# FFN remainders packed four to three, skip term on TensorE, three x slots, six half products on VectorE

## The diff under test

The 344 hidden columns of an expert were tiles of 128, 128 and 88. Now the remainders of four experts, each filled with zeros to 96, make three tiles of 128, which the second, third and fourth expert of a group carry as their tile 0; four experts have 11 tiles in place of 12. The up product of such a tile comes in four pieces of 32 columns, each with the scaled input of its own expert, of which two are now kept. TensorE opens y_ps with a product of xc with a diagonal matrix of Dp, and VectorE's skip-term operation is gone. The gated output overwrites z; z is copied only once the product with Wblk of the phase before is done. x has three slots in place of four. VectorE takes six halves by C per phase, not five, so GpSimd ten and not eleven. The tables of ticks are replaced, and so is the order of the work. The three FFN weights are loaded in three transfers in place of five. Cut to its core:

```diff
-FT = [(0, 128), (128, 128), (256, 88)]
-NFT = len(FT)
+PACK, PIECE = 4, 32
+NFT, GT = 3, 11
...
-CORE = {"exp": -10, "scan": -1, "dbu": -3, "dve_prod": 0, "pool_prod": 21, "sum": 30, "y0": 87, "y1": 8}
-PREP = {"dc1": 79, "dc0": 65, "sq": -15, "ms": -10, "rms": -10, "xn": 2, "xp0": 15, "conv0": 17, "xp1": 25, "conv1": 25,
-        "silu_xc": 27, "z0": 35, "zc0": 27, "z1": 44, "zc1": 43, "silu_z": 59, "wx": 41, "dbc": 40, "rows": 4, "dt0": 48,
-        "sp0": 48, "delta0": 55, "du0": 59, "dt1": 75, "sp1": 72, "delta1": 79, "du1": 82, "dd0": 49, "dd1": 86, "bc": 52}
-NEAR = {"dc1": 98, "dc0": 84, "sq": 14, "ms": 25, "rms": 24, "xn": 27, "xp0": 45, "conv0": 42, "xp1": 47, "conv1": 53,
-        "silu_xc": 59, "z0": 69, "zc0": 60, "z1": 72, "zc1": 67, "silu_z": 91, "wx": 76, "dbc": 75, "rows": 48, "dt0": 77,
-        "sp0": 77, "delta0": 84, "du0": 84, "dt1": 84, "sp1": 86, "delta1": 93, "du1": 101, "dd0": 71, "dd1": 109, "bc": 55}
-POST = {"x1": 8, "wblk": 83, "h": 91, "attn": 105, "x2": 105}
-POST_NEAR = {"x1": -65, "wblk": 17, "h": 14, "attn": 35, "x2": 56}
-FFN_AT = {"gb": 5, "xs": 2, "g0": 5, "g1": 10, "g2": 10, "burst": 5, "u0": 10, "u1": 17, "u2": 21, "hh0": 13, "hh1": 16,
-          "hh2": 21, "down": 28}
-START = {"load": -130, "bn": -60, "nb": -44, "xtok": -54, "xt": -38, "xT": -47, "lg": -32, "lg_sb": -35, "mx": -32,
-         "mi": -28, "gap": -17, "we": -31, "eq": -27, "den": -17, "inv": -27, "comb": -13, "ct": -12, "gates": -19}
-END = {"yt": 21, "xo": 32, "bn": 41, "nb": 62, "xtok": 61, "ht": 84, "h": 74, "store": 133, "acc": 10}
+CORE = {"exp": -10, "scan": -1, "dbu": -12, "dve_prod": 1, "pool_prod": 12, "sum": 30, "y0": 88, "y1": 8}
+PREP = {"dc1": 83, "dc0": 60, "sq": -20, "ms": -6, "rms": -10, "xn": -4, "xp0": 17, "conv0": 16, "xp1": 25, "conv1": 23,
+        "silu_xc": 27, "z0": 105, "zc0": 97, "z1": 114, "zc1": 106, "silu_z": 123, "wx": 46, "dbc": 38, "rows": 32, "dt0": 48,
+        "sp0": 52, "delta0": 57, "du0": 60, "dt1": 77, "sp1": 71, "delta1": 76, "du1": 79, "dd0": 63, "dd1": 135, "bc": 98}
+NEAR = {"dc1": 97, "dc0": 84, "sq": 14, "ms": 28, "rms": 24, "xn": 33, "xp0": 48, "conv0": 48, "xp1": 56, "conv1": 55,
+        "silu_xc": 59, "z0": 115, "zc0": 98, "z1": 116, "zc1": 105, "silu_z": 123, "wx": 68, "dbc": 62, "rows": 44, "dt0": 82,
+        "sp0": 74, "delta0": 79, "du0": 79, "dt1": 86, "sp1": 86, "delta1": 90, "du1": 91, "dd0": 100, "dd1": 146, "bc": 85}
+POST = {"x1": 35, "wblk": 92, "h": 91, "attn": 110, "x2": 105}
+POST_NEAR = {"x1": -69, "wblk": 18, "h": 13, "attn": 29, "x2": 40}
+FFN_AT = {"gb": 7, "xs": 3, "g0": 5, "g1": 9, "g2": 9, "burst": 5, "u0": 13, "u1": 18, "u2": 26, "hh0": 14, "hh1": 15,
+          "hh2": 21, "down": 32}
+START = {"load": -96, "bn": -59, "nb": -53, "xtok": -46, "xt": -29, "xT": -39, "lg": -29, "lg_sb": -34, "mx": -33,
+         "mi": -31, "gap": -32, "we": -30, "eq": -24, "den": -32, "inv": -27, "comb": -24, "ct": -10, "gates": -24}
+END = {"yt": 27, "xo": 33, "bn": 47, "nb": 60, "xtok": 67, "ht": 89, "h": 76, "store": 90, "acc": 4}
...
-DVE_UNITS = (0, 2, 3, 5, 6)
+DVE_UNITS = (0, 1, 3, 5, 6, 7)
...
+    if kind == 2:
+        return 1 + (n + 1) % 2
+    return 1 if n in (1, 3) else 0
+
+
+def before_in_slot(n):
+
+    return n - 2 if n in (2, 3, 4) else n - 1 if n > 4 else None
+
+
+def tiles_of(e):
+
+    return range(0 if e % PACK else 1, NFT)
+
+
+def tiles_until(x):
+
+    return GT * (x // PACK) + max(0, NFT * (x % PACK) - 1)
+
+
+def tile_number(x, ft):
+
+    return tiles_until(x) + (ft if x % PACK else ft - 1)
+
+
+def owner(e, c):
+
+    return e - e % PACK + (4 * (e % PACK - 1) + c) // 3
 
 
 def job_bank(x, job):
 
-    return "ab"[(7 * x + job) % 2]
+    return "ab"[(2 * tiles_until(x) + x + job) % 2]
+
+
+def g_job(x, ft):
+
+    return 1 + tile_number(x, ft) - tiles_until(x)
+
+
+def u_job(x, ft):
+
+    return len(tiles_of(x)) + g_job(x, ft)
...
+                    if j == 0:
+                        pe.wait_ge(xc_ready, 2 * k + b + 1)
+                        pe.matmul(y_ps[:, :], ddiag_sb[:, PHASE[w][1], b, :], xc_sb[:, w % 2, b, :],
+                                  start=True, stop=False).then_inc(y_skip, 1)
                     for c in range(NG):
                         g = HALVES * k + 2 * u + c // 2
                         last = pe.matmul(y_ps[SEL * c:SEL * (c + 1), :], sel_sum[:, :], work[:, g % RING, c % 2, :],
-                                         start=(j == 0), stop=(j == NJ - 1))
+                                         start=False, stop=(j == NJ - 1))
                     last.then_inc(summed, 1)
...
-                        ps = fill(job_bank(E * f + e, 4 + ft), hh_ready, NFT * (E * f + e) + ft + 1)
-                        pe.wait_ge(xs_ready, E * f + e + 1)
-                        pe.matmul(ps[0:fn, :], wu_sb[:, e, f0:f0 + fn], xs_sb[:, :], start=True, stop=True).then_inc(u_full, 1)
+                        x = E * f + e
+                        ps = fill(job_bank(x, u_job(x, ft)), hh_ready, tile_number(x, ft) + 1)
+                        pe.wait_ge(xs_ready, x + 1)
+                        if ft == 0:
+                            for c in range(NG):
+                                last = pe.matmul(ps[PIECE * c:PIECE * (c + 1), :],
+                                                 wu_sb[:, tile_number(e, ft), PIECE * c:PIECE * (c + 1)],
+                                                 xs_sb[:, owner(e, c) % 2, :], start=True, stop=True)
+                            last.then_inc(u_full, 1)
+                        else:
+                            pe.matmul(ps[:, :], wu_sb[:, tile_number(e, ft), :], xs_sb[:, e % 2, :], start=True, stop=True).then_inc(u_full, 1)
...
+                    for ft in tiles_of(e):
+                        pe.wait_ge(hh_ready, tile_number(E * f + e, ft) + 1)
+                        last = pe.matmul(d_ps[:, :], wd_sb[:, tile_number(e, ft), :], sg_sb[:, ft, :], start=(tile_number(e, ft) == 0),
...
-                            act.wait_ge(y_gated, 2 * (before - 1) + b + 1)
+                            act.wait_ge(wblk_full, before)
...
+                            act.activation(ddiag_sb[:, l, b, :], ident[:, :], ACT.Copy, scale=dp_sb[:, l, b:b + 1]).then_inc(aprep, 1)
...
-                    dve.scalar_tensor_tensor(y_ps[:, :], xc_sb[:, par, b, :], dp_sb[:, l, b:b + 1], y_ps[:, :],
-                                             ALU.mult, ALU.add).then_inc(y_skip, 1)
-                    dve.wait_ge(y_skip, 2 * k + b + 1)
                     dve.wait_ge(zs_ready, 2 * k + b + 1)
-                    if k > 0:
-                        dve.wait_ge(wblk_full, k)
-                    dve.tensor_tensor(y_sb[:, b, :], zs_sb[:, par, b, :], y_ps[:, :], ALU.mult).then_inc(y_gated, 1)
+                    dve.tensor_tensor(zs_sb[:, par, b, :], zs_sb[:, par, b, :], y_ps[:, :], ALU.mult).then_inc(y_gated, 1)
...
-                    if xn > 0:
-                        dve.wait_ge(u_full, NFT * xn)
-                    dve.tensor_tensor(xs_sb[:, :], xT_sb[:, f % 2, :], ps_of[job_bank(xn, 0)][:, :], ALU.mult).then_inc(xs_ready, 1)
-                for ft, (f0, fn) in enumerate(FT):
-                    if at := EXPERT_OF.get(t - FFN_AT[f"hh{ft}"]):
-                        f, e = at
-                        n = NFT * (E * f + e) + ft
+                    if xn > 1:
+                        dve.wait_ge(u_full, tile_number(xn - 1, 1))
+                    dve.tensor_tensor(xs_sb[:, e % 2, :], xT_sb[:, f % 2, :], ps_of[job_bank(xn, 0)][:, :], ALU.mult).then_inc(xs_ready, 1)
...
+        rows = a if name == "Wd" else a.transpose(0, 2, 1)
+        tiles = []
+        for e in range(0, E, PACK):
+            rest = np.zeros((PACK, 3 * PIECE, rows.shape[2]), rows.dtype)
+            rest[:, :F - 256] = rows[e:e + PACK, 256:]
+            rest = rest.reshape(3, 128, -1)
+            for i in range(PACK):
+                tiles += [rest[i - 1]] * (i > 0) + [rows[e + i, 0:128], rows[e + i, 128:256]]
+        return np.stack(tiles).transpose((1, 0, 2) if name == "Wd" else (2, 0, 1))
```

More of the change, by code:

```diff
@@ L161, in x_slot @@
 def x_slot(kind, n):
-    return XSLOTS * (kind - 1) + n % XSLOTS
-def job_bank(x, job):
-    return "ab"[(7 * x + job) % 2]
+    if kind == 2:
[11 more added lines that the diff above has]
+    return e - e % PACK + (4 * (e % PACK - 1) + c) // 3
+def job_bank(x, job):
+    return "ab"[(2 * tiles_until(x) + x + job) % 2]
[3 more added lines that the diff above has]
+    return len(tiles_of(x)) + g_job(x, ft)
 def build(nc, x, norm_w, Win, conv_w, conv_b, conv_rows, Wx, Wdt, bdt, A_log, Dp, Wblk, Wout, bout,
@@ L180, in signal @@
             return ctx.enter_context(nc.semaphore(name))
-        wg_sb = sb("wg_sb", [128, E, F])
-        wu_sb = sb("wu_sb", [128, E, F])
-        wd_sb = sb("wd_sb", [128, E, NFT, D])
+        wg_sb = sb("wg_sb", [128, E // PACK * GT, 128])
+        wu_sb = sb("wu_sb", [128, E // PACK * GT, 128])
+        wd_sb = sb("wd_sb", [128, E // PACK * GT, D])
```

(97 more changed lines are left out.)

## What the kernel has to compute

```python
def ffn(x):                               # E, F = 8, 344, top 2 of 8, all experts computed
    combine = softmax_over_top2(x @ Ws + bs)          # [tokens, E], zero outside the top 2
    g, u = x @ Wg, x @ Wu                             # [tokens, E, F]
    return sum_e(((silu(g) * u) @ Wd) * combine)

def mamba_block(x):                       # D_INNER = 256, D_STATE = 16, K_CONV = 4
    xp, z = split(rmsnorm(x) @ Win)
    xc = silu(causal_depthwise_conv(xp) + conv_b)
    dt, Bm, Cm = split(xc @ Wx)
    delta = softplus(dt @ Wdt + bdt)
    # over t: h = exp(delta*A)*h + (delta*xc)*B ;  y = sum_n h*C
    y = selective_scan(xc, delta, A, Bm, Cm) + xc * Dp
    return x + (y * silu(z)) @ Wblk

x = x + 0.5 * ffn(layernorm(x))
x = x + (4 x mamba_block)(layernorm(x)) @ Wout + bout
x = x + 0.5 * ffn(layernorm(x))
```

## Where the time went without the edit

| | before |
|---|---|
| time, median of three runs | 4566.4 us |
| profiled execution, span | 4554.2 us |
| TensorE busy | 3939.2 us (86%) |
| VectorE busy | 4047.9 us (89%) |
| ScalarE busy | 3342.2 us (73%) |
| GpSimd busy | 4093.5 us (90%) |

### One profiled run, no edit

One profiled execution on the slowest core, in us unless ns is written; L12 is line 12 of the kernel. 1 busy time (PEld: TensorE's weight loads), 2 busy tenths in 40 slices (PEclk: granted clock), 3 DMA queues, 4 the chain that ended last, 5 costly groups with the idle time before them and its releaser, 6 DMA issues.

```text
span 4554.2 us, 48397 instructions
## 1 busy us (share of the span) xinstructions
PE 3939.2 (86%) x11712; PEld 1280.3 (28%) x11712; DVE 4047.9 (89%) x5505; ACT 3342.2 (73%) x5047; POOL 4093.5 (90%) x1804
## 2 busy tenths in 40 slices
PE   7886777998999999899998999999899989678769
PEld 2221222232322323232232323223232323122223
DVE  2668898999999999999999999999999999889963
ACT  4566776777777777777778777777777777667734
POOL 0559999999999999999999999999999999999960
PEclk9897887999999999999999999999999999789969
DMA  2233544354434444544454445444444554444410
GB/s 72 61 78 95 115 106 98 85 118 110 97 87 112 107 93 99 114 104 96 98 112 96 97 101 119 95 97 101 112 92 89 117 113 91 101 99 95 99 41 5
DMA packets 154562, 434.46 MB, mean 95 GB/s; under 512 B 16429, under 2 KB 53230, under 8 KB 153903
## 3 DMA queue, kind: packets, MB, share of 16 engines
q1 hardware_dynamic: 154287, 431.36, 41.4%
HBM read 150.28 MB, written 12.58 MB: 36 GB/s over the span
## 4 chain that ended last, share of the span: by engine, by line
POOL 41%; issue 16%; DVE 14%; PE 12%; ACT 8%; DMA 3%; SPq 2%; DVEq 0%; ACTq 0%; POOLq 0%
POOL work L909 21%; POOL work L900 19%; DVE work L720 5%; DVE dA_ps L720 4%; SPq L363 2%; PE d_ps L434 2%; PE s_ps L481 2%; DVE work L725 2%; DMA bc_sb<-bc_rows 2%; ACT sg_sb L583 2%; ACT L583 1%; PE b_ps L427 1%; ACT dA_ps L556 1%; DMA dd_sb<-dd_src 1%; ACT L584 1%
## 5 line engine op out<-in xcount | busy, mean ns | idle before, releaser
L909 POOL TENSOR_TENSOR work<-dd_sb,bc_sb 128x2048 f32<-128x2048 f32 x512 | 2319.6, 4531 | 72.4 <-DMA dd_sb<-dd_src 72.2
L556 ACT ACTIVATE dA_ps<-dd_sb,a_sb 128x512 f32<-128x512 f32 x2048 | 1369.2, 684 | 643.1 <-DVE work L725 542.9
L900 POOL TENSOR_TENSOR work<-work,bc_sb 128x1024 f32<-128x1024 f32 x704 | 1655.9, 2359 | 35.1 <-DVE work L720 34.7
L720 DVE TENSOR_TENSOR_SCAN work<-dA_ps,work 128x512 f32<-128x512 f32 x1408 | 1646.7, 1203 | 40.7 <-POOL work L909 32.0
L720 DVE TENSOR_TENSOR_SCAN dA_ps<-dA_ps,work 128x512 f32<-128x512 f32 x640 | 780.9, 1220 | 10.9 <-ACT dA_ps L556 5.1
L434 PE MATMUL d_ps<-sg_sb,wd_sb 128*128 128x512 f32 (+1 forms) x1536 | 721.0, 601 | 18.8 <-DVE sg_sb L805 18.8
L405 PE MATMUL y_ps<-work,sel_sum 128*32 128x512 f32 x4096 | 580.3, 640 | 81.9 <-POOL work L900 53.7
L421 PE MATMUL a_ps<-xT_sb,wg_sb 128*128 128x512 f32 (+1 forms) x768 | 439.5, 655 | 87.1 <-ACT sg_sb L583 80.7
L421 PE MATMUL b_ps<-xT_sb,wg_sb 128*128 128x512 f32 (+1 forms) x768 | 434.5, 648 | 92.2 <-ACT sg_sb L583 87.8
L725 DVE TENSOR_TENSOR work<-dA_ps,bc_sb 128x512 f32<-128x512 f32 x640 | 435.8, 681 | 8.3
L427 PE MATMUL a_ps<-xs_sb,wu_sb 128*128 128x512 f32 (+1 forms) x768 | 412.2, 619 | 20.7 <-DVE sg_sb L805 16.2
(11 more groups left out here) (116 smaller groups left out, 3823.6 us busy)
## 6 DMA issues: line engine op xcount, KB each, us to landing
dd_sb<-dd_src SPq DMA_DIRECT2D x512, 512.0 KB, 8.5
bc_sb<-bc_rows SPq DMA_DIRECT2D x256, 512.0 KB, 5.8
xr_sb<-in_L_attn_x SPq DMA_DIRECT2D x16, 256.0 KB, 3.3
bc_rows<-dbc_sb SPq DMA_DIRECT2D x128, 32.0 KB, 1.7
x<-xr_sb SPq DMA_DIRECT2D x16, 256.0 KB, 3.6
xr_sb<-x SPq DMA_DIRECT2D x16, 256.0 KB, 2.9
out<-xr_sb SPq DMA_DIRECT2D x16, 256.0 KB, 2.3
wg_sb<-in_L_ffn_Wg SPq DMA_DIRECT2D x1, 1376.0 KB
```

What stands on the lines that cost most here:

```text
L556: act.activation(dA_ps[:, g % NDA, :], dd_sb[:, b, c, 0, :], ACT.Exp, scale=a_sb[:, l, b, j, c:c + 1]).then_inc(dA_ready, 1)
L720: dve.tensor_tensor_scan(dA if on_dve(i) else tile, dA, tile, 0.0, ALU.mult, ALU.add).then_inc(scanned, 1)
L900: pool.tensor_tensor(work[:, g % RING], work[:, g % RING], bc_sb[:, j, 0, :].unsqueeze(1).broadcast_to([128, 2, T]), ALU.mult).then_inc(po ...
L909: pool.tensor_tensor(work[:, g % RING:g % RING + 2].rearrange("p h c t -> p (h c) t"), dd_sb[:, b, :, 1, :], bc_sb[:, j, 1, :].unsqueeze(1 ...
```

## A guess before measuring

The scan, with GpSimd and VectorE nearly full, was taken to bound the kernel. 90 us from 60 steady phases plus 14 us from the remaining 600 us gave 4566 - 104 = 4462 us, range 4405 to 4522.

## On the chip

The kernel now needs 2.6% less time.

| | before | after |
|---|---|---|
| time, median | 4566.88 us | 4447.31 us |
| ratio, 95% interval | | 0.9738, 0.9726 to 0.9749 |
| profiled execution, span | 4554.2 us | 4446.2 us |
| TensorE busy | 3939.2 us | 3866.4 us |
| VectorE busy | 4047.9 us | 3971.1 us |

The account below looks back on a forecast made before the run.

Parts of the forecast that it names:

- both engines were full, and both would drop: Work per scan phase: GpSimd falls from 63.7 to 61.3 us, VectorE from 62.6 to 61.8 us.
- VectorE becomes the tighter one: In a scan phase after the change, VectorE's 61.8 us of work exceeds GpSimd's 61.3 us.
- The idle time: Tightest engine's idle time in a scan phase: 1.4 us before, 1.7 us allowed after.
- The phase: Length of a steady scan phase: 65.0 us before, 63.5 us after, 1.5 us less.
- Head and tail: Remaining 600 us outside the steady stretch: a twelfth fewer FFN tiles, a fortieth of that time, 14 us saved.
- 90 were forecast for 60: Steady stretch of about 3950 us: some 60 phases, each 1.5 us shorter, save 90 us.
- the total of 104: Whole kernel: 104 us saved, from 4566 to 4462 us.
- The way to the slower side: Later B and C loads: 4 us late every phase, phase about 66 us, 4620 us total; slower by over 0.2%: 0.06.

## Looking back

### Why the prediction was right, and where its sum was off

**The main cause.** GpSimd set the pace before, busy 979 us of a steady millisecond with VectorE at 963. One half product per phase left GpSimd (2.36 us there, 1.36 us on VectorE), and the skip term and one FFN tile in twelve left VectorE. With the half put back on GpSimd and all else kept, the kernel took 4572.6 us, against 4447.3 with it and 4566.9 before. The half moved alone into the kernel before took 4608.0 us, because VectorE became full: 967 us of a steady millisecond, with GpSimd at 927. It is the two together: the half relieves GpSimd, and the rest makes room on VectorE. Put back one at a time, the half costs 125.3 us, the skip term 87.7 and the twelve tiles 70.7; they add up to more than the 119.6 us gained, so the pieces do not pay independently of one another.

**That both engines were full, and both would drop: right.** The forecast gave GpSimd 61.3 us of work in a phase and VectorE 61.8. Over forty steady phases they work 61.7 and 61.4 us.

**That VectorE becomes the tighter one: not so.** GpSimd still has slightly more work, 61.7 us a phase against 61.4. In two of four windows one phase long it is busy almost without a gap (59.10 us of 59.10, 60.87 of 61.20), and these lost 2.2 us each, about the half product. One of the other two lost 2.0 us (68.7 to 66.7). The last lost nothing (68.0 to 68.3), and there both engines idle after the change, GpSimd 4.8 us and VectorE 4.1. So 8.9 us less GpSimd work in four phases became 5.6 us less time (4 x 1.41).

**The idle time: undersized.** The forecast allowed the tightest engine 1.7 us of it in a phase, and GpSimd has 2.2 where it had 1.4. Between 1000 and 3000 us its waits for the small steps of the router, which picks the top 2 experts, rose from 15.0 to 35.0 us, and those for VectorE's scans from 11.7 to 18.8. Two of these steps, which wait for VectorE to find the largest router scores and their places, waited 21.1 us after the change and 1.7 before it. With the new tables of ticks alone, under the old work, they waited 40.9. So the new order brings such waits by itself; that it is their cause under the new work too is not shown.

**The phase: 1.5 us less forecast, 1.41 measured** in the steady forty (65.35 to 63.94 us). The length before, 65.0 us, came from counting 123 starts in a millisecond and was 0.3 us short.

**Head and tail: the term that was mis-sized.** The 14 us for the stretches where FFN units run almost alone, taken as a fortieth of 600 us (which is 15), measured 5: the first opening product of the scan starts at 155.5 us where it was at 159.6, and from the start of the last phase to the end it is 222.6 us where it was 223.6. With the long first phase, 120.5 us where it was 123.3, it is 8. What was missed stands beside it: the first eight phases, with their pairs of interleaved samples, lost 2.3 us each (573.9 to 555.8 us together) and the last fifteen intervals 1.9 each (983.1 to 954.7). All 63 intervals lost 103 us where 90 were forecast for 60. The two errors nearly cancelled, and by that luck the total of 104 came out near the 108.0 us between the two profiled executions. The profiled execution of the kernel before was some 11 us faster than its timed median, so the rest of the 119.6 us stands in no trace.

**The way to the slower side did not come.** Loads of B and C issued later were to hold up GpSimd. They land in 5.3 us where they took 5.8, and GpSimd's opening products wait for no such load. Their waits for DMA in the whole run of the kernel after (us, times, longest) are for the other load:

```profile
POOL work L962 <- DMA dd_sb<-dd_src: 49.3, 8, 36.8
```

That is 49.3 us where it was 72.2; 36.8 of it is one wait, before the first product of the scan.

**TensorE: the chain misleads.** It makes up 39% of the chain that ended last where it was 12%. With its skip-term product left out, 31 us of TensorE's work in a steady millisecond, the kernel took 4458.7 us, no faster. With the FFN tiles of before put back, twelve for four experts and three more matmuls in a phase, VectorE did wait for TensorE: 23.3 us in 2000 for the gate product that it scales the FFN's input by, where it was 1.4. So TensorE has nothing to give back here and not much to spare.

**The order.** The new tables of ticks under the old work took 4664.8 us, 100 us more than the old ones. They go with the new work and are no gain of their own. How much the new work would lose in the old order stays open, and so does what the three slots for x and the three weight transfers are worth, as no run changed them alone.

The Trainium skill says in "Perfetto Trace Analysis", section "Optimizing Scalar/DVE Operations", that moving work between VectorE and GpSimd might not help, as they share an SBUF read port. Here it helped, once VectorE had room. In "SBUF — State Buffer", section "Who interferes with whom", it says that a VectorE operation with at most one SBUF input, outside the modes that use two ports, does not contend with GpSimd. The moved product reads the scan from PSUM (dA_ps) and only C from SBUF, and the trace agrees: with two such products more per phase, GpSimd's half product takes 2374 ns where it took 2362, and VectorE's product 680 where it took 679. No run here gave VectorE's product both of its inputs from SBUF.

### What to carry to other kernels

When two engines are both over 95% busy, price a transfer on both and ask what pays for it on the receiver: the half product alone made the kernel 43 us slower (4608.0 against 4564.8 us, measured side by side), and with the skip term moved to TensorE and the tiles packed it was worth 125 us. Look at windows of single phases, not at shares over a millisecond: here three windows of four became about 2 us shorter and the fourth did not, as both engines waited in it. Test a chain's verdict by taking the work away before believing it.

### What the runs showed of the hardware that was not expected

The up product of a packed tile, four pieces of 32 columns, costs TensorE about one full tile. From the timeline of TensorE in the kernel after (start, us, engine, line, operation):

```profile
2000.54 1.06 PE L475 MATMUL b_ps<-xs_sb,wu_sb 128*32 128x512 f32 x8
2001.54 1.12 PE L480 MATMUL a_ps<-xs_sb,wu_sb 128*128 128x512 f32 x2
```

The eight matmul records of the pieces fill 1.06 us, the next full product with its two records 1.12. Over the steady millisecond 256 records of such pieces into b_ps fill 36.4 us, 1.14 us for eight, and 126 records of full products into it 70.8 us, 1.12 for two. So a remainder whose parts need different inputs can be packed without paying four times.
